# The count of the first sort in the loop of the first normalisation, and a product moved into the neighbour sum

## The diff under test

The stage of the first count is gone as a stage of its own: its work stands in the loop of the first normalisation, two tiles for each chunk, and the phases of the normalisation are spread over one more chunk of lag, with eight input buffers instead of four. Turning, product and store of the mixed rows leave that loop and stand in the sum over neighbours, where each chunk of H is read back from memory; both copies out of PSUM are ScalarE's there. The preparation of the matrix and of the bias moves to the stage of shared rows, which now runs first.

```diff
-def first_norm(nc, k, s, x, wv, bv, wo, bo, H, Y):
+def first_norm(nc, k, s, x, H, hold, key, other, weight, rec):
+    X = 2 * R
     # SyncE
+                counts.sp_load(sp)
                 def load(c, u):
-                    after(sp, h_done, c - R + 1)
+                    after(sp, h_done, c - X + 1)
...
-                each_phases(sp, n, [load, (3, store), (6, store2)], R)
+                each_phases(sp, n, [load, (6, store)], X)
     # VectorE
+                counts.dve_split(dve)
...
-                def take(c, u):
-                    dve.wait_ge(hT_ps, c + 1)
-                    after(dve, y_ps, c - R + 1)
-                    nc.vector.tensor_copy(hT[:, u, :], psT[u % 2][:]).then_inc(hT_sb, 1)
-                each_phases(dve, n, [(1, coefs), (0, stats), (3, take)], R)
+                def hot(c, u):
+                    for q in range(2):
+                        counts.dve_hot(dve, c * 2 + q, u % 2 * 2 + q)
+                each_phases(dve, n, [(2, coefs), (0, stats), (0, hot)], X)
+                counts.dve_starts(dve)
     # ScalarE
-                each_phases(act, n, [(1, apply), (0, root), (4, take)], R)
+                each_phases(act, n, [(1, root), (2, apply)], X)
     # TensorE
-                each_phases(pe, n, [turn, mix], R)
+                counts.pe_turn(pe)
+                each(pe, s.tiles, lambda t, u: counts.pe_count(pe, t, u), R)
+                counts.pe_starts(pe)
...
-def sum_neighbours(nc, k, s, plan, H, edges, carry, hold, key, other, weight, rec):
+def sum_neighbours(nc, k, s, plan, H, Y, mix, edges, carry, hold, key, other, weight, rec):
     # SyncE
                 counts.sp_load(sp)
+                def load(c, u):
+                    after(sp, H_ps, c - R + 1)
+                    sp.dma_start(h[:, u], rows(H, c)).then_inc(hl[u], 16)
+                def store(c, u):
+                    sp.wait_ge(Y_sb, c + 1)
+                    sp.dma_start(rows(Y, c), y[:, u]).then_inc(ys[u], 16)
+                each_phases(sp, m, [load, (4, store)], R)
     # ScalarE
+                def take_turned(c, u):
+                    act.wait_ge(H_ps, c + 1)
+                    after(act, Y_ps, c - 1)
+                    nc.scalar.copy(hT[:, u % 2, :], psH[u % 2][:]).then_inc(H_sb, 1)
+                def take(c, u):
+                    act.wait_ge(Y_ps, c + 1)
+                    sent(act, ys, c, u)
+                    nc.scalar.copy(y[:, u].rearrange("p j d -> p (j d)"), psY[u % 2][:]).then_inc(Y_sb, 1)
+                each_phases(act, m, [(1, take_turned), (2, take)], R)
     # TensorE
-                each(pe, s.tiles, lambda t, u: counts.pe_count(pe, t, u), R)
+                def count(c, u):
+                    for q in range(2):
+                        counts.pe_count(pe, c * 2 + q, u % 2 * 2 + q)
+                def turn(c, u):
+                    landed(pe, hl, c, u)
+                    after(pe, H_sb, c - 1)
+                    for j in range(J):
+                        last = nc.tensor.transpose(psH[u % 2][:, j * P:(j + 1) * P], h[:, u, j, :], k.ident[:])
+                    last.then_inc(H_ps, 1)
+                def product(c, u):
+                    pe.wait_ge(H_sb, c + 1)
+                    after(pe, Y_sb, c - 1)
+                    rows_product(nc, psY[u % 2], hT[:, u % 2], mix.w, mix.ones, mix.bias[:].rearrange("p j d -> p (j d)")).then_inc(Y_ps, 1)
+                each_phases(pe, m, [(0, count), (1, turn), (2, product)], R)
...
 # program
-        first_norm(nc, k, s, a["x"], L0["wv"], L0["bv"], L0["wo"], L0["bo"], t["H"], t["Y"])
-        shared_rows(nc, k, L1, L3, shift_rows, still_rows)
+        shared_rows(nc, k, L0, L1, L3, shift_rows, still_rows, mix)
-                sort_edges(nc, k, s, src_sort, a["src"], a["dst"], a["edge_weight"], t["rec_src"])
+                first_norm(nc, k, s, a["x"], t["H"], src_sort, a["src"], a["dst"], a["edge_weight"], t["rec_src"])
+                place_edges(nc, k, s, src_sort, a["src"], t["rec_src"])
```

More of the change, by code:

```diff
@@ L470, in act_copies, with place_edges @@
         nc.scalar.copy(self.hotT[:, w, :], self.psH[q][:]).then_inc(self.hotT_sb, 1)
[L473 to L498, removed]
-                each(pe, s.tiles, lambda t, u: counts.pe_count(pe, t, u), R)
-                counts.pe_starts(pe)
+def place_edges(nc, k, s, hold, key, rec):
     with Stage(nc, f"place_{key.tensor.name}") as st:
@@ L743, in load_x @@
         sp.dma_start(dst, rows(x, c)).then_inc(sem, 16)
-def first_norm(nc, k, s, x, wv, bv, wo, bo, H, Y):
+def first_norm(nc, k, s, x, H, hold, key, other, weight, rec):
+    X = 2 * R
     with Stage(nc, "norm0") as st:
         norm = Norm(nc, st, k)
-        xin = st.sb("xin", [P, R, J, D])
+        xin = st.sb("xin", [P, X, J, D])
         h = st.sb("h", [P, R, J, D])
[L753 to L766, removed]
+        xl = [st.sem(f"xl{i}") for i in range(X)]
         hs = [st.sem(f"hs{i}") for i in range(R)]
-        ys = [st.sem(f"ys{i}") for i in range(R)]
-        h_done, hT_ps, hT_sb, y_ps, y_sb = (st.sem("h_done"), st.sem("hT_ps"), st.sem("hT_sb"),
-                                            st.sem("y_ps"), st.sem("y_sb"))
+        h_done = st.sem("h_done")
+        counts = KeyCounts(nc, st, k, s, hold, key, other, weight, rec)
         n = s.chunks
+        assert n * 2 == s.tiles
         with st.run() as block:
@@ L787, in store @@
                     sp.wait_ge(h_done, c + 1)
[L788 to L792, removed]
-                each_phases(sp, n, [load, (3, store), (6, store2)], R)
+                    sp.dma_start(rows(H, c), h[:, u % R]).then_inc(hs[u % R], 16)
+                each_phases(sp, n, [load, (6, store)], X)
+                counts.sp_end(sp)
@@ L794, in _ @@
                 all_landed(sp, hs, n)
-                all_landed(sp, ys, n)
             @block.gpsimd
             def _(pool):
[L799 to L804, removed]
+                counts.pool_clear(pool)
@@ L806, in _ @@
             @block.vector
             def _(dve):
[L808 to L828, removed]
+                counts.dve_split(dve)
                 def stats(c, u):
                     if isinstance(c, int) and c == n - 1:
-                        dve.wait_ge(xl[u], 16 * (c // R + 2))
+                        dve.wait_ge(xl[u], 16 * (c // X + 2))
@@ L833, in stats @@
                     else:
                         landed(dve, xl, c, u)
-                    norm.dve_moments(dve, xin[:, u], c, u)
+                    norm.dve_moments(dve, xin[:, u], c, u % R)
                 def coefs(c, u):
-                    norm.dve_coefs(dve, c, u, lambda: after(dve, h_done, c - R + 1))
-                def take(c, u):
-                    dve.wait_ge(hT_ps, c + 1)
-                    after(dve, y_ps, c - R + 1)
-                    nc.vector.tensor_copy(hT[:, u, :], psT[u % 2][:]).then_inc(hT_sb, 1)
@@ L844, in _ @@
-                each_phases(dve, n, [(1, coefs), (0, stats), (3, take)], R)
+                    norm.dve_coefs(dve, c, u % R, lambda: after(dve, h_done, c - R + 1))
+                def hot(c, u):
[3 more added lines that the diff above has]
+                counts.dve_starts(dve)
             @block.scalar
@@ L848, in root @@
                 def root(c, u):
-                    norm.act_root(act, c, u)
+                    norm.act_root(act, c, u % R)
                 def apply(c, u):
[L852 to L859, removed]
-                each_phases(act, n, [(1, apply), (0, root), (4, take)], R)
+                    sent(act, hs, c, u % R)
+                    norm.act_apply(act, h[:, u % R], xin[:, u], c, u % R).then_inc(h_done, 1)
+                each_phases(act, n, [(1, root), (2, apply)], X)
             @block.tensor
             def _(pe):
[L864 to L876, removed]
-                        last = nc.tensor.transpose(psT[u % 2][:, j * P:(j + 1) * P], h[:, u, j, :], k.ident[:])
-                    last.then_inc(hT_ps, 1)
-                def mix(c, u):
-                    pe.wait_ge(hT_sb, c + 1)
-                    after(pe, y_sb, c - 1)
-                    rows_product(nc, psY[u % 2], hT[:, u], wc, ones16, bias16[:].rearrange("p j d -> p (j d)")).then_inc(y_ps, 1)
-                each_phases(pe, n, [turn, mix], R)
+                counts.pe_turn(pe)
+                each(pe, s.tiles, lambda t, u: counts.pe_count(pe, t, u), R)
+                counts.pe_starts(pe)
 def column(v):
@@ L906, in sum_neighbours @@
         counts = KeyCounts(nc, st, k, s, hold, key, other, weight, rec)
-        n, quads = s.echunks, s.tiles // R
-        assert s.tiles % R == 0 and quads <= n
+        h, y = st.sb("h", [P, R, J, D]), st.sb("y", [P, R, J, D])
+        hT = st.sb("hT", [P, 2, CH])
+        psH = [st.ps(f"psH{i}", [P, CH]) for i in range(2)]
+        psY = [st.ps(f"psY{i}", [P, CH]) for i in range(2)]
+        hl, ys = ([st.sem(f"{v}{i}") for i in range(R)] for v in ("hl", "ys"))
+        H_ps, H_sb, Y_ps, Y_sb = (st.sem(v) for v in ("H_ps", "H_sb", "Y_ps", "Y_sb"))
```

(77 more changed lines are left out.)

## What the kernel has to compute

```python
h = relu(layernorm(x))                      # 50000 x 128
# layer 0: attention along edges A -> B
q, k, v = (h @ w + b for w, b in ((wq, bq), (wk, bk), (wv, bv)))   # heads of 16
score = segment_sum(q[A] . k[B], A) / max(count(A), 1)
out = (softmax(score) . v) @ wo + bo
x = batchnorm(out + h, g1, be1)
```

## Where the time went without the edit

| what | value |
|---|---|
| time, median of 3 runs | 5417.05 us (5415.86 to 5418.18) |
| the profiled execution, its own time | 5408.91 us |
| its span | 5407.1 us |
| mean granted TensorE clock | 0.847 |
| busy: PE, DVE, ACT, POOL | 3586.8, 3824.1, 2993.3, 2890.1 us |
| read from and written to HBM | 385.67 MB, 326.86 MB |

### Profiler output for the unedited kernel

The page is one execution under the profiler, slowest core; times in us unless marked ns, Lnnn a source line. Parts: engine busy times, 40 slices in busy tenths (PEclk is TensorE's granted clock), DMA queues, the critical chain, the costliest instruction groups (busy, mean ns, idle before and its releaser), DMA issues. The chain is left out here.

```text
span 5407.1 us, 93488 instructions
## 1 busy us (share of the span) xinstructions
PE 3586.8 (66%) x18936; PEld 2415.0 (45%) x18936; DVE 3824.1 (71%) x15144; ACT 2993.3 (55%) x8824; POOL 2890.1 (53%) x2795
## 2 busy tenths in 40 slices
PE   6688533999998988999977677756100024447764
PEld 5546411899997763444445455533100001124442
DVE  7788655999997982222268688788488877748763
ACT  8816300555554664554579566655366655559752
POOL 0027676566665663222200677747777745477377
PEclk9999755999999999999999899988555556669986
DMA  8802211111112873333389899965222224332122
GB/s 281 292 22 53 40 50 42 30 31 31 31 31 82 222 194 84 93 91 90 92 319 399 272 315 314 305 196 185 87 76 75 76 87 125 108 99 68 41 88 66
DMA packets 511248, 700.29 MB, mean 130 GB/s; under 512 B 127092, under 2 KB 286324, under 8 KB 511064
## 3 DMA queue, kind: packets, MB, share of 16 engines
q1 hardware_dynamic: 420120, 552.71, 32.2%
q0 software_dynamic: 90944, 145.77, 9.6%
HBM read 385.67 MB, written 326.86 MB: 132 GB/s over the span
## 5 line engine op out<-in xcount | busy, mean ns | idle before, releaser
L1402 ACT ACTIVATE mlp_g<-mlp_psG,mlp_b 128x512 f32<-128x512 f32 x392 | 269.3, 687 | 333.1 <-PE mlp_psG L1378 332.7
L1417 DVE SCALAR_TENSOR_TENSOR mlp_u<-mlp_psU,mlp_b,mlp_t 128x512 f32<-128x512 f32 x98 | 73.6, 751 | 532.3 <-PE mlp_psU L1384 532.3
L1433 POOL DMA_INDIRECT mlp_attr_rows<-in_edge_attr,dst_edge x196 | 195.2, 996 | 458.8 <-DMA attr_sorted<-mlp_attr_rows 419.8
L1433 POOL DMA_INDIRECT edge_from_rows<-normed_stream,edge_twice x196 | 211.3, 1078 | 366.7 <-DVE edge_twice L1714 307.2
L1049 POOL DMA_INDIRECT attend_hs<-normed,attend_gidx x196 | 275.7, 1407 | 220.2 <-ACT attend_gidx L1131 188.3
L1197 PE MATMUL attend_psM<-ident,attend_prod 128*128 128x128 f32 x3136 | 382.3, 275 | 0.8 <-DVE attend_prod L1119 0.8
L2538 PE MATMUL fold_psF<-dst_through,ones 128*128 128x1 f32 x2 | 0.6, 347 | 573.8 <-PEq L142 573.8
L1197 PEld LDWEIGHTS attend_psM<-ident,attend_prod 128*128 128x128 f32 x3136 | 375.2, 192 | 3.6 <-DVE attend_prod L1119 1.4
L1378 PE MATMUL mlp_psG<-mlp_t,mlp_w 128*128 128x512 f32 x784 | 355.3, 596 | 12.8 <-ACT mlp_t L1396 12.8
L1384 PE MATMUL mlp_psU<-mlp_g,mlp_w 128*128 128x512 f32 x784 | 352.3, 592 | 0.0
L1440 POOL DMA_INDIRECT out<-fold_y,dst_last x196 | 194.2, 991 | 221.3 <-ACT fold_y L2506 171.0
(11 more groups left out here) (590 smaller groups left out, 12864.7 us busy)
## 6 DMA issues: line engine op xcount, KB each, us to landing
normed_stream<-norm_xh SPq DMA_DIRECT2D x98, 512.0 KB, 4.6
edge_xh<-normed_stream SPq DMA_DIRECT2D x196, 256.0 KB, 5.8
norm_xin<-in_x SPq DMA_DIRECT2D x194, 256.0 KB
normed<-norm_h SPq DMA_DIRECT2D x98, 256.0 KB, 3.2
attended<-norm_y SPq DMA_DIRECT2D x98, 256.0 KB, 3.4
moments_y<-attended SPq DMA_DIRECT2D x98, 256.0 KB
mlp_out<-moments_turned SPq DMA_DIRECT2D x98, 256.0 KB
mlp_y<-mlp_out SPq DMA_DIRECT2D x98, 256.0 KB
```

Source lines behind the costliest of these rows:

```text
L1402: nc.scalar.activation(g[:, u % 2, m, :], psG[m][:], ACT.Gelu, bias=b1[:, m:m + 1]).then_inc(G_sb, 1)
L1417: nc.vector.scalar_tensor_tensor(u_sb[:, u, :], psU[u % 2][:], b2[:], t[:, u, :], ALU.add, ALU.add).then_inc(U_sb, 1)
L1433: pool.indirect_dma_start(out=dst, out_offset=None, in_=table, in_offset=bass.IndirectOffsetOnAxis(ap=idx, axis=0), bounds_check=bound, oo ...
```

## Measured

Run time went down by 1.5%.

| | before | after |
|---|---|---|
| median | 5416.45 us (4 runs) | 5333.70 us (4 runs, 5329.89 to 5339.11) |
| ratio | | 0.9854, 95% interval 0.9842 to 0.9866 |
| profiled execution: its own time, span | 5408.91, 5407.1 us | 5335.46, 5333.7 us |
| mean granted TensorE clock | 0.847 | 0.868 |
| first VectorE operation of placing | 362.50 us | 279.60 us |

The kernel is 82.7 us faster by the medians, and 72.6 to 85.6 us by the interval of the ratio (5416.45 times one minus its bounds), whose middle is 79 us. Placing starts 82.9 us sooner and the attention 80.9 us sooner; between the two nothing is lost but 2.4 us behind the last gather. The two profiled executions differ by only 73.4 us (their spans), because the code behind the sum stage, which is unchanged, took 4489.7 us in one and 4497.2 us in the other.

What follows compares the result with a forecast made beforehand. VectorE was to bound the joined loop (254 us) and GpSimd's gathers the sum stage (258 us); placing 74 us sooner, less 7 us for slowed gathers, gave 67 us less: 5350 us, 8 times in 10 between 5324 and 5388.

Steps and rivals of the forecast that it cites:

- Step 1: Joined first loop: with stores and hand-overs no longer limiting, VectorE sets its length.
- Step 2: Joined loop and count: 240.7 us less VectorE's copy 65.4 plus counting 78.7, 254 us.
- the two other terms: Joined loop: 78.7 us of counting added, 65.4 us of VectorE's copy of the turned rows removed.
- The terms ahead of the loop: Before the joined loop: constants and larger weight stage about 19 us, loading and splitting of keys 15 us.
- Step 3: Sum stage: GpSimd's gathers pace it at 258 us, TensorE's 2.27 us fits under 2.63 a chunk, transfers add 7 us.
- Step 4: Sum stage: clock stays at 0.50, stage grows from 258 to 445 us, kernel about 5535 us; chance of slower 0.06.
- The strongest rival: Sum stage: TensorE at clock 0.50 needs about 4.5 us a chunk, kernel about 5535 us; chance of slower 0.06.
- Step 5: First loop: loses a third of its transfers of three 25.7 MB tables; stores and hand-overs no longer limit.

## Afterwards

### Why the prediction was right, and where it was 16 us short

The prediction said 5350 us, in a range of 5324 to 5388, and the kernel took 5333.7: 67 us of gain forecast, 82.7 measured. Some 8 of the missing 16 us lie ahead of placing (288 us forecast, 279.6 measured) and 7 in the sum stage.

**The main cause.** The turning, product and store of the mixed rows left the first loop for the sum over neighbours, where they cost next to nothing because GpSimd's gathers set the pace there. With that move alone (the eight input buffers and the new lags with it, the count left as a stage of its own) the kernel took 5344.2 us, 66 us less than before; the first loop fell from 240.7 to 172 us, and the sum stage took 257.3 us between its first and last gather against 256.9 before. Joining the count with the loop, the product left where it was, gave 24 us, and on top of the move it gave about 13 us (ratios 0.9879 and 0.9854; placing began 11.2 us sooner, at 279.60 in place of 290.82 us). The gains do not add up, because the count is VectorE's work and VectorE sets both loops that it is joined to: with its end it lengthened the loop of before by 62.4 us (240.7 to 303.1) and the loop without the product by 72.5 us (172 to 244.5).

**Step 1: what sets the joined loop.** The forecast was VectorE, and it is: in the changed kernel it is busy 26.8 of 30 us. With one VectorE operation more for each of the 196 tiles, whose result nothing read, placing began 36.1 us later, 0.184 us for each.

**Step 2: its length, the step that failed.** The forecast took the 240.7 us of the old loop, less VectorE's copy of the turned rows (65.4 us), plus the old stage of the count (78.7 us): 254 us for the joined loop and its end. It took 244.5 us, from 35.07 to 279.60. The 240.7 us were taken as VectorE's, but in the old loop VectorE was busy only 26.4 of 30 us. It waited 18.3 us for its own statistics, which it does in the joined loop too (17.9 us). Besides, it stood idle 10.8 us ahead of operations that need other engines or transfers: 7.6 us ahead of its reciprocal (4.6 of them for ScalarE's root), 1.7 us ahead of its copy and 1.5 us ahead of the statistics. Of that 2.0 us are left in the joined loop. The first two lines are of the kernel before, the third of the kernel after (busy us, mean ns, then idle time ahead):

```profile
L701 DVE BATCH_NORM_AGGREGATE norm_ln_mv<-norm_ln_stats 128x2 f32<-128x6 f32 x392 | 37.2, 157 | 18.9 <-DVE norm_ln_stats L695 18.3
L714 DVE RECIPROCAL norm_ln_scale<-norm_ln_std 128x4 f32<-128x4 f32 x98 | 17.4, 178 | 7.6 <-ACT norm_ln_std L707 4.6 <-issue 0.3
...
L689 DVE RECIPROCAL norm_ln_scale<-norm_ln_std 128x4 f32<-128x4 f32 x98 | 16.9, 172 | 2.0 <-issue 2.0
```

Without the 10.8 us the same sum gives 243.2 us. The runs also give what the two other terms were worth: with the count alone joined and the product still in the loop, the loop and its end took 303.1 us, so the count added 62.4 us and not 78.7; moving the product then took off 58.6 us and not 65.4. The terms ahead of the loop were right: the weight stage ended at 19.06 us (19 forecast), and loading and splitting the keys took 16.0 us (15).

**Step 3: the sum stage.** The forecast added 7 us for gathers slowed by 51 MB more of transfers. They were not slowed: 256.2 us from first to last against 256.9, 1009 ns each on GpSimd against 1013. The stage's end grew by 2.4 us, as the attention starts 11.8 us after the last gather and not 9.4. The forecast that 2.27 us of TensorE work a chunk fit under 2.63 us of gathers held: TensorE was busy 31 to 35 of 40 us, and it did not set the pace.

**Step 4: the way to slower.** The strongest rival was a TensorE clock that stays at 0.50 in the sum stage, as before, with TensorE then too slow for its work and the kernel at about 5535 us. The clock did not stay there. In the first 25 us of the stage TensorE was busy 4.5 us and the granted clock was 0.50 (1.2 GHz); in the next 26 us it was busy 24.0 us and the mean was 0.90; then the clock was 1.00 (2.4 GHz), with means of 0.92 to 0.96 later, TensorE busy 31 to 35 of 40 us. The Trainium skill, "TensorE: Matmul & The Clock Gate", section "What's actually happening", says that the throttled state is the default and that activity releases it; this trace agrees, 0.50 to 1.00 in the same stage.

**Step 5: what the old loop gave up.** The forecast said that stores and hand-overs would no longer limit, and counted the lost third of the transfers. In the loop from which the product had gone, a third stream of the same size, put back from the same output buffers, made 199 us of 172. So with a third stream kept, the move takes about 41 of its 69 us off the loop, and the stream's leaving takes the other 27 us. In the other order the shares may differ, as no run took the stream out of the old loop, and with the stream put back ScalarE also waited 11.9 us for output buffers. The 41 us go with TensorE's product, with the copies that VectorE and ScalarE no longer make and with the four input buffers that were added, which were not separated. For ScalarE's copy speaks an estimate: the 172 us of the loop without it, ScalarE busy 30.0 of 30, and the 55.2 us of the copy are 227 us of the old 240.7, or 28.3 of 30, where 29.0 were measured. Against the buffers speaks that VectorE waited only 0.6 us for x in the old loop. The chunk of lag that the change puts between the hand-overs of VectorE and ScalarE had no part in the joined loop: with the lags of before in it the ratio was 0.9852 against 0.9854.

### What to carry to other kernels

Before adding work to a loop, take the busy time of the engine that will set it and its own hand-overs, not the time of the loop in which another engine set the pace; the time that it waits for the other engine is a gain that a sum by loop times hides. Work for idle engines can be nearly free in a stage that another engine paces: 98 products on TensorE and 196 copies on ScalarE went into 256 us of gathers, and only the end of the stage grew, by 2.4 us. When a change has two halves, time each alone: here the move of the product gave 66 of some 80 us, and the joining of the count gave 24 alone and 13 on top.

### What the runs showed of the hardware

A DMA share of 1.00 was not the ceiling of the transfers. The first loop of before moved x in and two tables out at 327 to 330 GB/s with a share of 0.99 to 1.00; three streams of the same size, of 256 KB transfers, ran at 376 to 405 GB/s, at a share of 1.03 to 1.05, once the product had left the loop and a second store of each normalised chunk had taken the third stream's place, and only then did VectorE wait for x (28.0 us in all). The Trainium skill, "Perfetto Trace Analysis", section "Identifying the Most-Contended Engine", advises judging DMA by HBM utilisation instead of occupancy, since 16 engines make occupancy misleading; this case agrees, with 330 against 405 GB/s at nearly the same share.

The indirect gathers, 128 rows of 512 bytes each, were not slowed by other traffic that raised the DMA share in the sum stage from 0.17 to about 0.8: 1013 and 1009 ns each on GpSimd, 59.6 us of gaps in both, and VectorE waited 59.3 us for the gathered rows before and 58.1 us after.
